# A vision block with top-2 experts: tokens of 24 of 32 groups sorted by expert pair instead of run through all eight experts

### What is the reference?

```python
h = einsum('bnk,ek->bne', patches(x), W) + b              # patches 16x16x3 -> 64
h = concatenate([cls_tok, h], axis=1)                     # (128, 197, 64)
xn = layernorm(h)
q, k = xn @ Wq.T, xn @ Wk.T
h = h + softmax(q @ k.T * 64 ** -0.5) @ xn
xn = layernorm(layernorm(h)) * gamma + beta
logits = xn @ Wr + br                                     # 8 experts
top_vals, top_idx = top_k(logits, 2)
w_full = one_hot(top_idx, 8) weighted by softmax(top_vals)
for e in range(8):
    y += (gelu(xn @ W1[e] + b1[e]) @ W2[e] + b2[e]) * w_full[..., e, None]   # 64 -> 128 -> 64
h = h + y
```

### What was edited?

Groups 0 to 23 are no longer run densely. In the attention stage their residual rows are transposed (tokens on partitions) and copied to `rows_all`, with the two weights, the reciprocal deviation and the token's number in four more columns. The routing, 31 steps for four groups instead of 15, also finds the pair of experts, counts, ranks the tokens within their pair (with TensorE) and gives each a row in the DRAM tensor `sorted_rows`, in one region for each of 28 pairs. GpSimd writes them there with one indirect DMA for each 99 rows, eight for each group. Weights of each pair are laid out in DRAM at the start. After the last sorted batch a table of the blocks of 128 rows is computed, and the end of each region is padded.

In the expert stage, groups 24 to 31 take their 64 dense turns as before, and 176 blocks run beside them, two or three for each turn: load rows and the pair's weights, statistics and normalization (VectorE), transpose, two first layers, two gelus and second layers, transpose back, weighting and sum (VectorE), and an indirect DMA of 128 rows to the output. Two of four probability tiles in a step are normalized by ScalarE, not GpSimd. The hardware loops are unrolled. In the diff below DENSE is 8, TURNS is 64, NB is 176 and GROUP is 3.

```diff
+    DENSE = out_dense.shape[0]
+    SPARSE = NQ - DENSE                 # 24
+    GROUP = -(-NB // TURNS)
+    SLOTS = 24
...
     @block.sync
+                sp.wait_ge(table_vec, TABLE_VEC)
+                for c in range(PAIRS):
+                    at = sp.value_load(pad_at[0:1, c:c + 1], min_val=0, max_val=PAIRS * CAP)
+                    sp.dma_start(sorted_rows[bass.ds(at, P), :], pads[P * c:P * c + P, :]).then_inc(pads_saved, 16)
+                sp.dma_start(block_table.rearrange("o (p s) -> (o p) s", s=2), block_row[:, :]).then_inc(table_saved, 16)
...
+                def load_block(b):
+                    s = b % SLOTS
+                    wait(sp, block_stored[s], 16 * (b // SLOTS))
+                    at = sp.value_load(block_table[0:1, b:b + 1], min_val=0, max_val=PAIRS * CAP_BLOCKS + PAIRS - 1)
+                    sp.dma_start(block_rows[s][:, :], sorted_rows[bass.ds(at * P, P), :]).then_inc(block_loaded[s], 16)
+                    weights = pair_weights[bass.ds(at // CAP_BLOCKS, 1), :, :].rearrange("c p h -> (c p) h")
+                    sp.dma_start(block_pair[s][:, :], weights).then_inc(block_loaded[s], 16)
...
+                sp.wait_ge(rows_scattered, 16 * SPARSE * PIECES)
+                AHEAD = 3
...
     @block.tensor
+                    def turn_rows():
+                        pe.wait_ge(h1_ready, t)
+                        wait(pe, xnT_ready, last_quad(t + 1))
+                        for n in range(CHUNKS):
+                            s = (n // 2) * N + START[n % 2]
+                            last = nc.tensor.transpose(var_bank[0:C, n * P:n * P + P], h1_of(t - 1)[:, s:s + C], identity)
+                        last.then_inc(hT_done, 1)
...
+                        for n in range(CHUNKS):
+                            s = (n // 2) * N + START[n % 2]
+                            nc.tensor.matmul(xc_bank[0:C, RAW * n:RAW * n + 2 * E], xc2[:, s:s + C],
+                                             wr_block[:, :], start=True, stop=True)
+                            last = nc.tensor.matmul(xc_bank[0:C, RAW * n + 2 * E:RAW * n + RAW],
+                                                    stat2[:, s:s + C], mean_halves, start=True, stop=True)
...
+                        nc.tensor.matmul(to, before, pair_count[:, :, :], start=True, stop=False)
+                        for q in range(BATCH):
+                            counts = pair_count[:, q, :].unsqueeze(1).to_broadcast([C, BATCH - q, PAIRS])
+                            last = nc.tensor.matmul(to[:, q + 1:BATCH + 1, :], every, counts,
+                                                    start=False, stop=(q == BATCH - 1))
...
+                for r in range(TURNS + 4):
+                    if 0 <= r - 3 < TURNS:
+                        pair_second_layers(r - 3)
+                    if 0 <= r - 2 < TURNS:
+                        second_layer(r - 2)
+                    if r < TURNS:
+                        turn_blocks(r)
+                    if 0 <= r - 4 < TURNS:
+                        turn_back(r - 4)
+                    if 0 <= r - 1 < TURNS:
+                        pair_first_layers(r - 1)
+                    if r < TURNS:
+                        first_layer(r)
...
     @block.scalar
-                    for e in range(E):
-                        if e + 2 < E:
-                            gelus(u, p, e + 2)
+                for r in range(TURNS + 4):
+                    if 0 <= r - 3 < TURNS:
+                        take_pair_y(r - 3)
+                    if r < TURNS:
+                        take_turned(r)
+                    if 0 <= r - 1 < TURNS:
+                        pair_gelus(r - 1)
+                    if r < TURNS:
+                        gelus(r)
...
     @block.gpsimd
+                def scatter_rows(u):
+                    pool.wait_ge(hT_taken, u + 1)
+                    for m in range(PIECES):
+                        r = (u % BATCH) * PIECES + m
+                        nc.gpsimd.indirect_dma_start(
+                            sorted_rows, bass.IndirectOffsetOnAxis(row_at[:, u // BATCH, r:r + 1], 0),
+                            rows_all[:, u, m, :], None).then_inc(rows_scattered, 16)
...
+                def scatter_result(b):
+                    s = b % SLOTS
+                    pool.wait_ge(sorted_ready, b + 1)
+                    nc.gpsimd.indirect_dma_start(
+                        out_sorted, bass.IndirectOffsetOnAxis(block_rows[s][:, ID:ID + 1].bitcast(u32), 0),
+                        sorted_result[s][:, :], None).then_inc(block_stored[s], 16)
```

More of the change, by code:

```diff
@@ L34, in vit_block_program @@
     BATCH = 4
-    BATCHES = NQ // BATCH
-    ROWS_BATCH = BATCH * CHUNKS * 2
+    ROWS_BATCH = BATCH * PIECES
     BANK = 512
+    DENSE = out_dense.shape[0]
+    SPARSE = NQ - DENSE
+    SORTED_BATCHES = SPARSE // BATCH
+    DENSE_BATCHES = DENSE // BATCH
+    PAIRS = E * (E - 1) // 2
+    FIRST_PAIR = [sum(E - 1 - k for k in range(i)) for i in range(E)]
+    CAP = sorted_rows.shape[0] // (PAIRS + 1)
+    CAP_BLOCKS = CAP // P
+    ROW = sorted_rows.shape[1]
+    W_LO, W_HI, RSTD, ID = D, D + 1, D + 2, D + 3
+    RAW = 2 * E + 2
+    NB = block_table.shape[1]
+    TURNS = DENSE * E
+    GROUP = -(-NB // TURNS)
+    HALF_NB = NB // 2
+    PAIR_COLS = pair_weights.shape[2]
+    SLOTS = 24
+    ROUND = 2.0 ** 23
     ctx = ExitStack()
@@ L52, in vit_block_program @@
         center, mean, identity = (mats_sb[:, j, :] for j in range(3))
+        mean_halves = mean[:, 0:P:D]
+        ranks_sb = sb("ranks_sb", [P, 2, P])
+        before, every = (ranks_sb[0:C, j, 0:C] for j in range(2))
         center_r = sb("center_r", [P, P], f32r)
@@ L89, in vit_block_program @@
         setup_mm = sem("setup_mm")
[L91 to L95, removed]
+        pair_bias_ready = sem("pair_bias_ready")
+        pairs_saved = sem("pairs_saved")
         h_hi = [sb(f"hidden_hi{p}", [P, T], f32r) for p in range(2)]
@@ L112, in vit_block_program @@
         WIDE = [C, ROWS_BATCH, E]
[L113 to L121, removed]
-            sb(name, [C, ROWS_BATCH]) for name in
-            ("top1", "top2", "best", "gap", "exp_gap", "sum_exp", "weight1", "weight2"))
+        raw = sb("raw", [C, 2, BATCH, CHUNKS, RAW])
+        logits = sb("logits", [C, DENSE, CHUNKS, 2, E])
+        scaled, rest, is_max, ranked, first, second, part_a, part_b = (
+            sb(name, WIDE) for name in
+            ("scaled", "rest", "is_max", "ranked", "first", "second", "part_a", "part_b"))
+        (top1, top2, best, best1, best2, gap, exp_gap, sum_exp, weight1, weight2, key, low_first, low_second,
+         lo_a, lo_b, hi_a, hi_b, log_var, in_row) = (
+            sb(name, [C, ROWS_BATCH]) for name in
+            ("top1", "top2", "best", "best1", "best2", "gap", "exp_gap", "sum_exp", "weight1", "weight2", "key",
+             "low_first", "low_second", "lo_a", "lo_b", "hi_a", "hi_b", "log_var", "in_row"))
+        pair_room = sb("pair_room", [P, 2, ROWS_BATCH, PAIRS])
+        of_pair, at_pair = pair_room[0:C, 0, :, :], pair_room[0:C, 1, :, :]
+        w1_sb = pair_room[:, :, :, :].rearrange("p k r c -> p (k r c)")[:, 0:E * P].rearrange("p (e h) -> p e h", e=E)
+        pair_count = sb("pair_count", [C, BATCH + 1, PAIRS])
+        pair_base = sb("pair_base", [C, BATCH, PAIRS])
+        pair_next = sb("pair_next", [C, PAIRS])
+        same = sb("same", [C, BATCH, PIECES, PIECES])
+        row_sum = sb("row_sum", [C, ROWS_BATCH])
+        row_at = sb("row_at", [C, SORTED_BATCHES, ROWS_BATCH], u32)
+        pad_at = sb("pad_at", [1, PAIRS], i32)
+        (held, shifted, rounded, blocks, blocks_to, back) = (
+            sb(name, [HALF_NB, PAIRS]) for name in ("held", "shifted", "rounded", "blocks", "blocks_to", "back"))
+        ended = sb("ended", [HALF_NB, 2, PAIRS])
+        moved = sb("moved", [HALF_NB, 2, PAIRS])
+        block_sum = sb("block_sum", [HALF_NB, 2])
+        block_row = sb("block_row", [HALF_NB, 2], i32)
         tok_bank = banks[0]
@@ L183, in vit_block_program, with steps @@
         EMBED = (range(0, 2), range(2, 3), range(3, 4), range(4, KC))
         def last_quad(count):
-            return min(count, NQ) if isinstance(count, int) else count
-        def steps(engine, step, before={}):
-            for t in range(-2, LOOP_START):
+            return min(count, NQ)
+        def steps(step, before={}):
+            for t in range(-2, NQ + 2):
                 before.get(t, lambda: None)()
[L194 to L201, removed]
+                step(t, t % 2, stages(t))
@@ L231, in vit_block_program, with first_block, group @@
         out_stored = [sem("out_stored0"), sem("out_stored1")]
[L233 to L242, removed]
+        block_loaded = [sem(f"block_loaded{s}") for s in range(SLOTS)]
+        block_stored = [sem(f"block_stored{s}") for s in range(SLOTS)]
+        stats_ready, mean_ready, normed_ready = sem("stats_ready"), sem("mean_ready"), sem("normed_ready")
```

(159 more changed lines are left out.)

716 lines of the change are left out of this document (511 added, 205 removed).

### What does the profiler show before the change?

How to read it: one execution, slowest core, us unless ns; L and a number is a source line. 1 busy time by engine, 2 the same in 40 slices (tenths; PEclk the granted TensorE clock), 3 DMA queues, 4 the chain that set the end, 5 groups by cost and what they waited for, 6 DMA issues and landing times.

```text
span 861.0 us, 16890 instructions
## 1 busy us (share of the span) xinstructions
PE 827.8 (96%) x5014; PEld 403.9 (47%) x5014; DVE 630.1 (73%) x1427; ACT 506.0 (59%) x1162; POOL 136.8 (16%) x188
## 2 busy tenths in 40 slices
PE   5999999999999999999985999999999999999997
PEld 2455555555555555555553333333333333333332
DVE  1477788878878787787864677777777777777776
ACT  1376666666766766666643555555555555555554
POOL 0122222323223232232312000000000000000000
PEclk9899999999999999999955999999999999999999
DMA  9455455364453554544070366777667876777662
GB/s 359 168 211 205 147 211 189 149 230 163 179 222 139 203 207 145 212 178 162 5 152 5 75 146 146 147 169 153 146 142 148 169 150 144 146 150 169 147 145 65
DMA packets 54144, 137.78 MB, mean 160 GB/s; under 512 B 12256, under 2 KB 49504, under 8 KB 50144
## 3 DMA queue, kind: packets, MB, share of 16 engines
q1 hardware_dynamic: 54112, 137.38, 56.8%
HBM read 130.10 MB, written 7.26 MB: 160 GB/s over the span
## 4 chain that ended last, share of the span: by engine, by line
PE 94%; DVE 3%; ACT 1%; issue 1%; DMA 1%; DVEq 0%; SPq 0%; ACTq 0%
PE psum L488 23%; PE psum L496 22%; PE psum L334 16%; PE psum L384 7%; PE psum L372 6%; PE psum L398 6%; PE psum L442 3%; PE psum L467 3%; PE psum L457 2%; PE psum L419 2%; PE psum L409 1%; PE psum L431 1%; PE psum L420 1%; PE psum L432 1%; DMA xt<-x_in 1%
## 5 line engine op out<-in xcount | busy, mean ns | idle before, releaser
L615 ACT ACTIVATE gelu<-psum,b_full 128x788 f32<-128x788 f32 x256 | 220.9, 913 | 163.5 <-PE psum L488 163.5
L864 DVE SCALAR_TENSOR_TENSOR weighted<-psum,b_sb,wb 128x394 f32<-128x394 f32 x256 | 160.7, 628 | 100.4 <-PE psum L496 87.0
L488 PE MATMUL psum<-x,w_gamma 64*128 64x394 f32 x1024 | 207.0, 523 | 5.3 <-ACT gelu L615 5.0
L496 PE MATMUL psum<-gelu,w_sb 128*64 128x394 f32 x1024 | 198.8, 510 | 0.0
L334 PE MATMUL psum<-xt,tok_w_sb 128*64 128x392 f32 x768 | 156.4, 518 | 6.7 <-DMA xt<-x_in 6.7
L488 PEld LDWEIGHTS psum<-x,w_gamma 64*128 64x128 f32 x1024 | 89.2, 188 | 120.5 <-ACT gelu L615 81.5
L880 DVE TENSOR_TENSOR result<-weighted,result 128x394 f32<-128x394 f32 x224 | 125.4, 560 | 0.1
L496 PEld LDWEIGHTS psum<-gelu,w_sb 128*64 128x64 f32 x1024 | 62.4, 136 | 120.7 <-issue 88.1
L541 ACT ACTIVATE probs<-psum,nmax 99x197 f32<-99x197 f32 x256 | 108.3, 430 | 3.2 <-DVE nmax L748 3.2
L748 DVE TENSOR_REDUCE nmax<-psum 99x2 f32<-99x394 f32 x128 | 69.4, 563 | 50.0 <-PE psum L372 50.0
L917 POOL TENSOR_TENSOR probs<-probs,rsums 99x394 f32<-99x394 f32 x64 | 55.7, 871 | 207.7 <-DVE rsums L753 207.7
(11 more groups left out here) (92 smaller groups left out, 809.2 us busy)
## 6 DMA issues: line engine op xcount, KB each, us to landing
xt<-x_in SPq DMA_DIRECT2D x31, 2352.0 KB, 8.8
wb<-w_rows SPq DMA_DIRECT2D x64, 788.0 KB, 9.6
tokens_out<-result SPq DMA_DIRECT2D x32, 197.0 KB, 8.6
xt<-x_in SPq DMA_DIRECT2D x3, 784.0 KB, 6.4
w_rows<-w_turned SPq DMA_DIRECT2D x48, 16.0 KB, 6.3
h_store<-w_in SPq DMA_DIRECT2D x1, 512.0 KB, 6.1
w_sb<-w_in SPq DMA_DIRECT2D x1, 256.0 KB, 10.7
tok_w_sb<-tok_w_in SPq DMA_DIRECT2D x1, 192.0 KB, 2.3
```

The source lines that it names most:

```text
L488: last = nc.tensor.matmul(z1_banks[e % 2][:, half, 0:T], w1_gamma[a:b, e, :], x2[p][a:b, :], start=True, stop=True)
L496: last = nc.tensor.matmul(y_bank[e % 4][D * half:D * half + D, 0:T], w2_sb[:, e, :], gelu[e % 4][:, half, :], start=True, stop=True)
L615: nc.scalar.activation(gelu[e % 4][:, :, :], z1_banks[e % 2][:, :, 0:T], ACT.Gelu, bias=b1_full[:, e:e + 1]).then_inc(gelu_ready, 1)
L864: nc.vector.scalar_tensor_tensor(weighted[e % 2][:, :], y_bank[e % 4][:, 0:T], b2_sb[:, e:e + 1], wb[p][:, e, :], ALU.add, ALU.mult)\
```

### What were the times without the change?

| what | value |
|---|---|
| time, median of 3 | 862.04 us (858.8 to 862.42) |
| time of the profiled execution | 862.83 us |
| span of the profiled execution | 861.0 us, 16,890 instructions |
| TensorE busy | 827.8 us (96%) |
| VectorE busy | 630.1 us (73%) |
| ScalarE busy | 506.0 us (59%) |
| GpSimd busy | 136.8 us (16%) |
| mean granted clock of TensorE | 0.965 of full |
| chain of waits that ended last | TensorE 94%, VectorE 3% |
| moved by DMA | 137.78 MB, mean 160 GB/s |

### What did the forecast say?

The prediction took TensorE to bound both stages. It summed 862 + 5 (expert stage) + 35 (attention stage) + 10 (gap) = 912 us, and said 898 us because added attention work may fill idle time; range 815 to 990.

### Faster or slower?

The edit cost 12.7% of the run time.

The changed kernel takes 968.25 us (median of 4, 965.71 to 974.9) against 860.42 us for the kernel before in the same comparison: ratio 1.127, 95% interval 1.120 to 1.135. It is 108 us slower; the forecast was 36 us slower.

What follows compares the result with a forecast made beforehand.

Steps and rivals of the forecast that it cites:

- 5 (expert stage): Expert stage: 295 us of blocks replace 288 us of dense turns, so level, perhaps +5 us with filling and draining.
- 35 (attention stage): Attention stage: added transposes, raw variance and ranking, less the second variance, cost +1.3 to 1.6 us a group, about 35 us.
- 10 (gap): Between the stages: the table, 28 pad stores and first block loads in series add about 10 us.
- the two smaller terms: The added times forecast for the attention stage, about 35 us, and for the gap between stages, about 10 us.
- the largest term: Expert stage: 295 us of TensorE work for 176 blocks against 288 us of dense turns removed, perhaps +5 us.
- 1.7 us a block: Expert stage: TensorE's twelve instructions a block, eight at 0.13 us for layers and four at 0.16 us for transposes.
- the scatters: GpSimd's row scatters, 192 then 176, had no row; over 1.5 us each they would pace both stages, stretching the range upward.
- Every fp32 matmul here appears as two: TensorE's instruction count for a block: two transposes and two pairs of layer matmuls were counted as twelve instructions.
- Short matmuls overlap better, 1.1 us a block, about 810 us: Expert stage: short matmuls of independent blocks overlap better, saving 100 us there; strongest way to faster, which had 0.30.
- the row transposes: Attention stage, TensorE: four row transposes, counted as eight instructions, add about 1.3 us a group.
- the second variance: Attention stage, TensorE: its two matmuls, under 0.9 us a group for 24 groups, go away.
- the ranking: Attention stage, TensorE: ranking tokens within their pair adds about 0.4 us per group.

### Why the prediction had the direction and missed the size

The main cause of the measured 108 us is that the expert stage, where 24 groups' dense work was removed, became no shorter to speak of (399 to 386 us), because SyncE's queue feeds it one block each 1.86 us: a register read from a table in DRAM, register arithmetic and two transfers, in series. With constant addresses in place of the read, that stage took 288 us and the kernel 871.6 us instead of 968.3; with the read made twice, the kernel took 1109.7 us, 0.80 us more for each of 176 blocks. What the sorting costs elsewhere, 76 us in the attention stage and 43 us between the stages, was then paid with almost nothing against it. Even with constant addresses, the 111 us that the expert stage was shorter than before went there, and the kernel stayed at 872 us against 862.

The prediction's sum was 862 + 5 (expert stage) + 35 (attention stage) + 10 (gap) = 912 us, lowered by judgement to 898. Measured, the three terms were -13, +76 and +43 us. So the number was missed in the two smaller terms, by 41 and 33 us, while the largest term came out near its forecast by luck: TensorE's work was priced 123 us too high (295 us for the blocks instead of 176 x 0.98 = 172), and SyncE's queue, priced at nothing, cost 98 us (386 us instead of the 288 with constant addresses).

Point by point:

- "The expert stage comes out level, perhaps +5 us": the prediction had TensorE bound the stage at 1.7 us a block. TensorE took 0.98 us a block and was busy 69% of the time; SyncE took 1.86 us. The step that failed is the one that costed only TensorE, though the diff had a register read and two dependent transfers for each block in one queue. No row of the kernel before had such a read; it should have stood as an open term with a range, as the scatters did.
- The 1.7 us were 1.04 us for the layers and 0.64 us for the transposes. Measured with constant addresses: 0.63 and 0.35 us. "Every fp32 matmul here appears as two" is wrong for transposes: the profile counts one instruction for each (176 for 176 blocks; and before, 512 for 16 transposes in each of 32 steps, which could have been counted). The layers' instructions were priced at 0.13 us by rows of other shapes (64x197 and 99x99) and took 0.08 us.
- "Short matmuls overlap better, 1.1 us a block, about 810 us" was named as the way to the other side. Its price of a block was about right and its conclusion was not: another engine paced the stage, and even with constant addresses the kernel took 872 us, since the attention stage and the gap cost more than the sum gave them.
- The attention stage was to cost 35 us more and cost 76. TensorE's added work was no more than forecast: from first start to the start of what follows, the router and variance matmuls take 1.4 us a step instead of 0.7 (forecast 0.8 more), the row transposes 0.6 instead of the forecast 1.3, about what the second variance gave back (0.56), and the ranking 1.05 us for four groups; about 1 us a group, 24 us in all. Missing were three terms. Two tiles of probabilities now stand in ScalarE's queue behind the first norm, and TensorE waits 1.3 us for one in each step, those of the dense groups too; with tile 1 moved ahead the plain step fell from 15.2 to 14.1 us (13.1 before) and the kernel from 968 to 947 us. Each fourth step is 1 us longer still, with VectorE's pair count of 1.8 us in the chain of waits; that this is the cause was not tried. And 40 stores of pair weights at the start stood in SyncE's queue ahead of a load of pixels; issued eight groups later, one step fell from 23.6 to 15.2 us, of which 4.8 us were left at the end of the stage.
- The gap was to cost 10 us more and cost 43. The prediction listed its parts (table, 28 pad stores, first loads) but took the gap before as 35 us at a low clock; those 35 us were mostly the tail of the attention stage, and no more than 0.7 us lay between its last matmul and the first of the expert stage. Pad stores with constant addresses, half as long (18.6 us instead of 35.8), took off 9 us. The rest, as the chain shows it, is VectorE's last routing, the serial weights by token in SyncE's queue and the first block's landing behind them; no run took these away.
- GpSimd's scatters, feared at over 1.5 us, are busy 0.98 us and follow each other every 1.29 us, and GpSimd holds 1% of the changed kernel's chain. They do fill GpSimd for 10.3 us of a step: with the two tiles given back to it, the kernel took 998 us.

### What carries over to other kernels?

When a change makes work data-dependent, write down for every queue what it must do for one unit of work (block, row, tile), the register reads and the issuing queue too, and compare the longest with the compute engines: where all of them run side by side, the longest sets the stage, as here. Work removed from the bounding engine is worth only the distance to the next one, and an engine that sat idle in the old profile gives no row for what it will cost. Where an operation is moved to another engine, look at what stands before it in that engine's order, not only at whether the engine has room.

### What did the runs show of the hardware?

- A register read from DRAM by SyncE is seen as 445 ns (271 ns from SBUF, in the loop of the pad stores), but one more for each block made the queue's beat 0.75 us longer (1.85 to 2.6) and the kernel 0.80 us a block. The Trainium skill (Runtime: NRT & Kernel Launch, Instruction fetch mechanics) gives some 200 ns for the load of a register and says that loads are round trips; the runs here show more for one read with what stands behind it, so the measured number is the one to plan with.
- A transfer with a register address holds SyncE's queue for 0.33 us, for 34 KB of rows as for 129.5 KB of weights, plus about 0.24 us to the next with its arithmetic; a block's rows land 1.7 us and its weights 2.1 us after issue as a median.
- A 128x128 transpose of fp32 data is one instruction in the profile, 0.17 to 0.18 us each; a matmul of fp32 data is two. Two first layers that use 64 rows each run at the same time, 0.33 us for both.
- In the middle of the expert stage TensorE's granted clock was 0.88 with TensorE busy 69% of the time, 0.98 with constant block loads (89% busy), and 0.79 with two register reads for each block (61%): means over a stretch, between the two levels, 1.2 and 2.4 GHz. The clock was lower where TensorE was idle more; that it followed from the idle time is argued from this order, not tried.
